# A state-space scan moved from the projection stage into the gate and up products of a fused layer, with its inputs kept in DRAM

## What was changed

The projection no longer scans. Each unit of xp is stored to DRAM in f32 through GpSimd's queue, from 10 rotating buffers; ScalarE's copy of a unit waits for the store of the unit ten before it. dt is stored to DRAM as well, and the 80 selection products go. Their work moves to the gate and up groups of pairs 2 to 21, four pieces of a scan to a pair: SyncE's queue loads xp, and dt by broadcast over 64 partitions for each head; ScalarE takes the exponential in place; VectorE scans two pieces ahead of each group's own work; GpSimd's queue stores the result. There are two buffers for xp and two for dt. The normalised tile has two buffers instead of one, and dt's products run two units later than before. The core of the diff:

```diff
+NXP = 10
+NBF = 8
+NPC = 5
+NV = NE * NPC
+FIRST_PAIR = 2
+PC0 = (0, 256, 768, 1280, 1792)
+PCL = (256, 512, 512, 512, 512)
...
+def batches(i):
+    b = 2 * (i - FIRST_PAIR)
+    return (b, b + 1) if 0 <= b < NV // 2 else ()
...
-    sel_in = nc.dram_tensor("sel_in", [64, NE * P], BF16, kind="ExternalInput").ap()
     y_out = nc.dram_tensor("y_out", [TR, DM], F32, kind="ExternalOutput").ap()
 
+    xp_scr = nc.dram_tensor("xp_scr", [NE, P, T], F32, kind="Internal").ap()
+    dt_scr = nc.dram_tensor("dt_scr", [32, T], F32, kind="Internal").ap()
...
+    xp = [at(f"xp{i}", 163840 + 2048 * i, [P, QW], F32) for i in range(NXP)]
+    xpbf = [at(f"xpbf{i}", 184320 + 1024 * i, [P, QW], BF16) for i in range(NBF)]
...
+    xs_b = [at(f"xs{i}", 202752 + 2048 * i, [P, QW], F32) for i in range(2)]
+    as_b = [at(f"as{i}", 206848 + 2048 * i, [P, QW], F32) for i in range(2)]
...
     def pe_dt(ch, et):
         for si, (seg, ln) in enumerate(SEGS[ch]):
             u = unit(ch, et, si)
             TE.wait_ge(s_xpb, u + 1)
             if et == 0 and seg >= 2:
-                TE.wait_ge(s_spz, seg)
-            b = 6 if seg == 0 else 7
+                TE.wait_ge(s_spz, seg - 1)
+            b = 6 + seg % 2
             TE.matmul(ps[0:32, b * 512:b * 512 + ln], wdt_s[:, et * 32:(et + 1) * 32],
-                      bf_slot(ch, et, seg, ln),
+                      xpbf[u % NBF][:, 0:ln],
                       start=(et == 0), stop=(et == NE - 1)).then_inc(s_dt, 1)
...
-    def pe_sel(ch, u):
-        n = len(SEGS[ch])
-        et, si = (u - U0[ch]) // n, (u - U0[ch]) % n
-        seg, ln = SEGS[ch][si]
-        if et == 0:
-            TE.wait_ge(s_dtr, seg + 1)
-        if u == 0:
-            TE.wait_ge(s_spz, 1)
-        if u >= 1:
-            TE.wait_ge(s_a, u)
-        c0 = 0 if seg == 0 else 256
-        TE.matmul(bank(6, ln), sel[64:128, et * P:(et + 1) * P], dthl[64:128, c0:c0 + ln],
-                  start=True, stop=True).then_inc(s_sel, 1)
...
-                        if kt == NK - 1:
-                            inst.then_inc(s_xp, 1)
-                        if ch and et == 0 and kt == 7:
-                            pe_dt(ch - 1, 15)
-                        if ch and et >= 2 and kt % 4 == 3 and (et - 2) * 4 + kt // 4 < n_sel:
-                            pe_sel(ch - 1, U0[ch - 1] + (et - 2) * 4 + kt // 4)
-                for e2 in range(et):
-                    if dt_after(ch, e2) == et:
-                        pe_dt(ch, e2)
+                    inst.then_inc(s_xp, 1)
+                if et >= 2:
+                    pe_dt(ch, et - 2)
+                elif ch:
+                    pe_dt(ch - 1, 14 + et)
...
-                        if g == 0 and k == 0 and h == 0 and kt == 7:
-                            pe_dt(3, 15)
-                        if g == 0 and 2 <= k <= 5 and kt % 4 == 3:
-                            pe_sel(3, 64 + 4 * (k - 2) + 2 * h + kt // 4)
+                        if g == 0 and k == 0 and kt == 7:
+                            pe_dt(3, 14 + h)
...
-            if ch:
-                AC.wait_ge(s_ys[et], 16 * ch)
-            dst = xpw[:, et * 256:(et + 1) * 256] if seg == 0 else xp[et][:, :]
-            AC.activation(out=dst, in_=bank(u % 4, ln), func=AF.Copy).then_inc(s_xpe, 1)
...
+    def act_a(v):
+        et, pc = v // NPC, v % NPC
+        AC.wait_ge(s_va[v % 2], 32 * (v // 2 + 1))
+        AC.activation(out=as_b[v % 2][:, 0:PCL[pc]], in_=as_b[v % 2][:, 0:PCL[pc]], func=AF.Exp,
                       scale=negA_s[:, et:et + 1]).then_inc(s_a, 1)
...
+            if g % 2 and batches(i):
+                act_a(2 * batches(i)[0])
+                act_a(2 * batches(i)[0] + 1)
...
+            if g % 2 and batches(i):
+                act_a(2 * batches(i)[1])
+                act_a(2 * batches(i)[1] + 1)
...
+        VE.tensor_add(out=zd[seg % 2][:, 0:ln], in0=zr[:, 0:ln],
+                      in1=zl[:, 0:ln]).then_inc(s_dtr, 1)
...
+    def dve_scan(v):
+        et, pc, sl = v // NPC, v % NPC, v % 2
+        ln = PCL[pc]
+        VE.wait_ge(s_a, v + 1)
+        VE.wait_ge(s_vx[sl], 16 * (v // 2 + 1))
+        if pc:
+            VE.wait_ge(s_scan, v)
+            init = state[:, et:et + 1]
+        else:
             init = 0.0
-        elif seg == 1:
-            VE.wait_ge(s_scan, u)
-            init = xpw[:, et * 256 + 255:et * 256 + 256]
-        else:
-            init = state[:, et:et + 1]
-        inst = VE.tensor_tensor_scan(out=buf, data0=a_b[u % 2][:, 0:ln], data1=buf, initial=init,
+        inst = VE.tensor_tensor_scan(out=xs_b[sl][:, 0:ln], data0=as_b[sl][:, 0:ln],
+                                     data1=xs_b[sl][:, 0:ln], initial=init,
                                      op0=ALU.mult, op1=ALU.add)
-        if 1 <= seg <= 3:
+        if pc < NPC - 1:
             vchain(inst)
-            inst = VE.tensor_copy(out=state[:, et:et + 1], in_=xp[et][:, 511:512])
+            inst = VE.tensor_copy(out=state[:, et:et + 1], in_=xs_b[sl][:, ln - 1:ln])
...
+                if g % 2 and batches(g // 2):
+                    dve_scan(2 * batches(g // 2)[0])
+                    dve_scan(2 * batches(g // 2)[0] + 1)
+                elif g % 2 == 0 and batches(g // 2 - 1):
+                    dve_scan(2 * batches(g // 2 - 1)[1])
+                    dve_scan(2 * batches(g // 2 - 1)[1] + 1)
...
+    def pool_xp(ch):
         for et in range(NE):
-            n = len(SEGS[ch])
-            GP.wait_ge(s_scan, U0[ch] + et * n + n)
-            GP.dma_start(out=ys_scr[ch, :, et, :], in_=xp[et][:, :]).then_inc(s_ys[et], 16)
-            if ch == 3 and et == 7:
-                for e2 in range(4):
-                    GP.wait_ge(s_ys[e2], ys_done)
-                pool_w(1)
+            for si, (seg, ln) in enumerate(SEGS[ch]):
+                u = unit(ch, et, si)
+                GP.wait_ge(s_xpe, u + 1)
+                GP.dma_start(out=xp_scr[et, :, PC0[seg]:PC0[seg] + ln],
+                             in_=xp[u % NXP][:, 0:ln]).then_inc(s_xps[u % NXP], 16)
+            if ch and et == 5:
+                pool_dt(SEGS[ch - 1][0][0])
+            if ch == 1 and et == 8:
+                pool_dt(1)
+
+    def pool_dt(seg):
+        ln = PCL[seg]
+        GP.wait_ge(s_dtr, seg + 1)
+        if seg:
+            GP.wait_ge(s_dts, 16 * seg)
+        GP.dma_start(out=dt_scr[:, PC0[seg]:PC0[seg] + ln],
+                     in_=zd[seg % 2][:, 0:ln]).then_inc(s_dts, 16)
+
+    def pool_ys(v):
+        et, pc, sl = v // NPC, v % NPC, v % 2
+        if pc:
+            GP.wait_ge(s_scan, v + 1)
+            GP.dma_start(out=ys_scr[pc - 1, :, et, :], in_=xs_b[sl][:, :]).then_inc(s_ys[sl], 16)
...
+        pool_xp(0)
+        pool_xp(1)
+        pool_xp(2)
...
+        pool_xp(3)
+        for sl in range(NXP):
+            GP.wait_ge(s_xps[sl], 16 * xp_stores(sl))
+        pool_w(1)
+        pool_dt(4)
+        pool_w(2)
+        pool_w(3)
...
+            if g % 2 and batches(g // 2):
+                pool_ys(2 * batches(g // 2)[0])
+                pool_ys(2 * batches(g // 2)[0] + 1)
+            elif g % 2 == 0 and batches(g // 2 - 1):
+                pool_ys(2 * batches(g // 2 - 1)[1])
+                pool_ys(2 * batches(g // 2 - 1)[1] + 1)
+            if g + 2 < NG:
+                pool_w(g + 2)
...
+    def sp_v(v):
+        et, pc, sl = v // NPC, v % NPC, v % 2
+        c0, ln = PC0[pc], PCL[pc]
+        if v >= 2:
+            SY.wait_ge(s_scan, v - 1)
+            if ys_stores(v, sl):
+                SY.wait_ge(s_ys[sl], 16 * ys_stores(v, sl))
+        SY.dma_start(out=xs_b[sl][:, 0:ln], in_=xp_scr[et, :, c0:c0 + ln]).then_inc(s_vx[sl], 16)
+        for hd in range(2):
+            SY.dma_start(out=as_b[sl][64 * hd:64 * hd + 64, 0:ln],
+                         in_=dt_scr[2 * et + hd:2 * et + hd + 1, c0:c0 + ln].broadcast_to([64, ln])
+                         ).then_inc(s_va[sl], 16)
...
+            if batches(i):
+                if i == FIRST_PAIR:
+                    for sl in range(NXP):
+                        SY.wait_ge(s_xps[sl], 16 * xp_stores(sl))
+                    SY.wait_ge(s_dts, 16 * 5)
+                    sp_v(0)
+                    sp_v(1)
+                sp_v(2 * batches(i)[1])
+                sp_v(2 * batches(i)[1] + 1)
...
+            if batches(i + 1) and i >= FIRST_PAIR:
+                sp_v(2 * batches(i + 1)[0])
+                sp_v(2 * batches(i + 1)[0] + 1)
```

More of the change, by code:

```diff
@@ L3 @@
 import numpy as np
-import ml_dtypes
 import concourse.bass as bass
@@ L56, with ys_stores, xp_stores @@
 NB = 14
-ST_AT = ((5, 7, 9, 11), (6, 8, 9, 11), (5, 7, 9, 11), ())
-NM_AT = ((6, 8, 10, 12), (7, 9, 11, 12), (6, 8, 10, 12), ())
-TR_AT = ((8, 10, 12, 14), (10, 12, 13, 14), (8, 10, 12, 14), ())
+ST_AT = ((5, 7, 9, 11), (5, 7, 9, 11), (5, 7, 9, 11), ())
+NM_AT = ((6, 8, 10, 12), (6, 8, 10, 12), (6, 8, 10, 12), ())
+TR_AT = ((8, 10, 12, 14), (8, 10, 12, 14), (8, 10, 12, 14), ())
+NXP = 10
[8 more added lines that the diff above has]
+    return (b, b + 1) if 0 <= b < NV // 2 else ()
```

(161 more changed lines are left out.)

## The program it belongs to

```python
xn = layernorm(x)                                  # x: 4 x 4096 x 2048
# state-space part
xp = xn @ W_in.T
dt = softplus(xp @ W_dt.T + b_dt)                  # 32 heads of 64 channels
a  = exp(dt[..., None] * -exp(log_A))
ys[t] = a[t] * ys[t-1] + xp[t]                     # along the sequence
y_ssm = ys @ W_out.T
# feed-forward part, int8 weights
fuse = silu((xn @ w_gate) * s_gate) * ((xn @ w_up) * s_up)
y_ffn = (fuse @ w_down) * s_down
out = x + y_ssm + y_ffn
```

## The kernel as it stood

| | before |
|---|---|
| time, median of 3 runs | 3038.95 us |
| lowest, highest | 3033.22, 3368.87 us |
| span of the profiled execution, slowest core | 3032.1 us |
| the profiled execution's own time | not given apart; the lowest of the three times, 3033.22 us, is the nearest to its span |
| spans of the 8 cores | 3018.9 to 3032.1 us |
| TensorE busy | 2905.1 us (96%) |
| VectorE, ScalarE busy | 1530.3 us, 443.8 us |

### Profiler output for the unedited kernel

How to read it: one execution, slowest core, us unless ns; L and a number is a source line. 1 busy time by engine, 2 the same in 40 slices (tenths; PEclk the granted TensorE clock), 3 DMA queues, 4 the chain that set the end, 5 groups by cost and what they waited for, 6 DMA issues and landing times.

```text
span 3032.1 us, 34749 instructions; the slowest of 8 cores (3018.9 to 3032.1 us)
## 1 busy us (share of the span) xinstructions
PE 2905.1 (96%) x13504; PEld 1306.5 (43%) x13504; DVE 1530.3 (50%) x1710; ACT 443.8 (15%) x528; POOL 88.8 (3%) x169
## 2 busy tenths in 40 slices
PE   4978988999999999999999999979999999999999
PEld 3523333444444444444444444434444444444444
DVE  3345566656565665656566565623211455514544
ACT  3333422121211112121111212100000000000000
POOL 1010001000000000000000000000000000000000
PEclk9988999999999999999999999999999999999999
DMA  9313214243343424334342433489977688976875
GB/s 208 91 25 81 49 21 101 67 90 82 75 92 79 91 66 91 79 78 91 80 91 66 90 77 80 90 193 239 266 241 256 238 279 266 290 265 238 284 252 172
DMA packets 201120, 425.33 MB, mean 140 GB/s; under 512 B 10432, under 2 KB 133440, under 8 KB 180608
## 3 DMA queue, kind: packets, MB, share of 16 engines
q1 hardware_dynamic: 175664, 313.92, 38.5%
q0 software_dynamic: 25296, 109.19, 13.3%
HBM read 297.38 MB, written 100.66 MB: 131 GB/s over the span
## 4 chain that ended last, share of the span: by engine, by line
PE 92%; DVE 4%; DMA 2%; issue 1%; ACT 1%; DVEq 0%; SPq 0%; ACTq 0%
PE ps L362 51%; PE ps L419 25%; PE ps L296 7%; PE ps L393 6%; DVE xp L598 2%; DMA xt<-x_full 1%; DMA xb<-x_full 1%; PE ps L261 1%; PE ps L240 1%; ACT ab L471 0%; PE ps L276 0%; ACT xn L437 0%; DVE stat L540 0%; DVE xpbf L571 0%; DVE B L714 0%
## 5 line engine op out<-in xcount | busy, mean ns | idle before, releaser
L419 PE MATMUL ps<-B,F 128*128 128x512 bf16 x3584 | 775.7, 380 | 5.9 <-DVE B L714 5.9
L362 PE MATMUL ps<-X,wop 128*128 128x512 f16 x3072 | 685.1, 379 | 1.1 <-ACT ab L471 1.1
L419 PEld LDWEIGHTS ps<-B,F 128*128 128x128 bf16 x3584 | 350.9, 98 | 430.5 <-issue 9.0
L362 PEld LDWEIGHTS ps<-X,wop 128*128 128x128 f16 x3072 | 300.0, 98 | 363.6 <-issue 3.0
L296 PE MATMUL ps<-X,win 128*128 128x512 f16 x1024 | 256.1, 399 | 0.0
L393 PE MATMUL ps<-wo,ysT 128*128 128x512 bf16 x1024 | 224.6, 383 | 19.5 <-DMA wo<-woT 14.5
L362 PE MATMUL ps<-SA,wop 128*128 128x512 f16 x1024 | 233.3, 381 | 4.8 <-DVE wop L620 4.8
L362 PE MATMUL ps<-X,wr 128*128 128x512 f16 x1024 | 232.0, 379 | 0.0
L362 PE MATMUL ps<-SD,wop 128*128 128x512 f16 x1024 | 232.0, 379 | 0.0
L362 PE MATMUL ps<-SC,wr 128*128 128x512 f16 x1024 | 231.5, 379 | 0.0
L648 DVE TENSOR_TENSOR s4b<-s4b,ps 128x1024 f32<-128x1024 f32 x64 | 78.2, 1221 | 263.0 <-PE ps L362 263.0
(11 more groups left out here) (92 smaller groups left out, 1776.6 us busy)
## 6 DMA issues: line engine op xcount, KB each, us to landing
F<-f_scr SPq DMA_DIRECT2D x56, 2048.0 KB, 9.9
wr<-wgu POOLq DMA_DIRECT2D x64, 1024.0 KB, 5.5
f_scr<-fop SPq DMA_DIRECT2D x32, 1792.0 KB, 13.8
raw<-wd SPq DMA_DIRECT2D x80, 512.0 KB, 10.5
xb<-x_full SPq DMA_DIRECT2D x18, 1024.0 KB, 6.2
xt<-x_full SPq DMA_DIRECT2D x64, 256.0 KB, 8.1
r_scr<-ot SPq DMA_DIRECT2D x64, 256.0 KB, 6.6
B<-wd POOLq DMA_DIRECT2D x16, 1024.0 KB, 14.1
```

Of the source, the lines that this page charges most:

```text
L362: inst = TE.matmul(bank(bk + h), lhs[:, kt, :], rhs[:, kt, h * 512:(h + 1) * 512], start=bool(first) and kt == 0, stop=(kt == 7), skip_gro ...
L419: inst = TE.matmul(bank(tp), Ft[:, kt, off:off + P], B_b[b % 2][kt // 16][:, kt % 16, :], start=(kt == 0 and st not in (1, 3, 5)), stop=(k ...
```

## Expected

TensorE was taken to bound the kernel, waiting only in the projection stage while scans run beside it. The sum was 3039 - 95 - 11 + 17 + 3 = 2953 us, range 2925 to 2990.

## Timing with the edit

The kernel now needs 3.0% less time.

| | before | after |
|---|---|---|
| ratio after to before, 95% interval | | 0.970 (0.961 to 0.979) |
| lowest of 7 runs | 3033.22 us | 2935.29 us |
| median of 7 runs | 3076.58 us | 2993.78 us |
| span of a core at full clock, profiled execution | 3020.1 us (core 1) | 2917.3 us (core 6) |

A forecast was written before the change was run, and what follows sets the result against it.

The forecast's parts named there:

- the price in chunk 0: Chunk 0 of the projection: first xp store behind sixteen weight loads lands at 105 to 110 us, stalling TensorE 17 us.
- The gain of the projection: Chunks 1 to 3: 48 units at 3.88 us plus eight transposed tiles make 194 instead of 289 us, 95 us gained.
- The mechanism as told: Chunks 1 to 3: the chain runs through the scans and the dt copies queued behind them on VectorE.
- Group 0: Group holding the last scans: 41.0 us falls to 30 us without scans and selections, operand-sum waits staying; 11 us gained.
- The price in the groups: Gate and up groups: moved scans add about 2 x 1.6 us of VectorE to a group; 3 us allowed in all.
- The way to no gain: Pairs with scans: late broadcast loads delay ScalarE's copies, holding TensorE 6 us in each of 20 pairs; 3073 us.

## Looking back

### Why the prediction was right, and where a term was off

The forecast was 2953 us, 2925 to 2990, from a kernel of 3039 us. The lowest run after is 2935.29 us, and the ratio, 0.970 (0.961 to 0.979), is a gain of 3.0%. Most of the 18 us between forecast and lowest run comes from one mis-sized term, the price in chunk 0, and from the start of the sum at the median of 3039 us, where the lowest run before took 3033.22 us.

**The main cause.** The kernel became faster because TensorE no longer waits, runs selections or falls to the lower clock in chunks 1 to 3 of the projection: 94.5 of the 102.8 us between the traced cores. While the scans ran beside the projection, every scan needed a selection product of TensorE, an exponential of ScalarE and a scan of VectorE, in turn, and TensorE's own next step, the dt product, stood behind them. Leaving exactly this chain out of the old kernel brought chunks 1 to 3 of the projection from 288.05 to 193.66 us; the change brings them to 193.56 us, and the whole kernel ran at 0.965 (0.963 to 0.968) of its time without the chain.

**The gain of the projection.** Forecast: 95 us, from 48 units at the undisturbed pace of 3.88 us and 8 us of transposes, against 289 us measured. Measured: 94.5 us. The pace was read where no scan was active, and it held for all 48 units, because nothing else in VectorE's or ScalarE's work comes near TensorE's: VectorE is busy for 74.5 of the 193.56 us.

**The mechanism as told was too narrow.** The prediction put the waits down to scans and copies queued on VectorE. With the scan instructions alone taken out, the projection still took 256.84 us and TensorE still waited 27.9 us for copies; the scans' own time is 31 of the 94.5 us. With all of the work kept but scans and dt products moved one unit apart, it took 242.17 us. The largest part that came back with all work in place, 46 us, was thus lost because the two engines waited for each other once a unit. The sum did not suffer, since it went by the pace without any of it.

**Group 0.** Forecast 41 to 30 us; measured 41.07 to 29.97 us, the wait of 4.8 us for VectorE's operand sums staying as it was.

**The price in chunk 0, mis-sized.** The step was: the first store of xp stands behind all sixteen weight loads, lands at 105 to 110 us, and stalls TensorE for 17 us. The mechanism is there and the size is not. GpSimd's instructions in the changed kernel, core 6, show the store's issue; ScalarE's timeline shows the copy that waits for its buffer:

```profile
49.43 0.56 POOL L783 DMA_DIRECT2D xp_scr<-xp  x1 [18.94 <-ACT xp L433]
```

```profile
90.03 0.38 ACT L433 ACTIVATE xp<-ps 128x256 f32<-128x256 f32 x1 [15.63 <-DMA xp_scr<-xp]
```

and TensorE's:

```profile
85.11 0.50 PE L269 MATMUL ps<-xpbf,wdt_s 128*32 128x256 bf16 x2
90.56 3.57 PE L289 MATMUL ps<-Xw,win 128*128 128x256 f16 x16 [4.96 <-ACT xp L433]
93.93 4.43 PE L289 MATMUL ps<-X,win 128*128 128x512 f16 x16
```

The store landed 40.5 us after its issue, at 90 us, where the median of these stores in the first 150 us is 4.5 us. TensorE ran out of banks at 85.6 us and stood for 5.0 us on this core, 7.8 and 9.2 us on cores 0 and 7, then ran two units partly at the lower clock. The error was to take the DMA share of 0.90, a mean over 50 to 100 us, for weight loads that go on behind 100 us. They end before: the sixteen loads of core 6 after (issued at 22.0 to 29.8 us), and GpSimd's queue (q0) and SyncE's (q1), which fetches the tiles of x, from 50 to 90 us (packets, MB, share of the 16 DMA engines):

```profile
L816 POOL DMA_DIRECT2D win<-winT x16: 531/592/655, 22.0 to 29.8; - x16
...
DMA to landing us min/median/max: 9.1/40.2/59.7
```

```profile
q0 software_dynamic: 1998, 7.10, 98.0%
q1 hardware_dynamic: 98, 0.67, 5.0%
```

The last load, issued at 29.8 us, landed 59.7 us later, at 89.5 us, and the store right behind it. The Trainium skill (DMA: Bandwidth & Descriptors, Queues, rings and completion order) says of the rings of SyncE's and ScalarE's queues that an engine consumes descriptors in ring order; this store on GpSimd's queue agrees: it landed at 90 us, behind the last of the loads issued before it, at 89.5 us. The kernel before shows the same: its last load landed at 92.4 us (core 5, issued at 32.5 us, 59.9 us to landing), and from 90 to 100 us GpSimd's queue took only 10.4% of the engines.

On core 6 chunk 0 took 103.0 us from its first product of xp to chunk 1 (45.20 to 148.18 us), against 95.4 us on core 1 before (49.53 to 144.95 us): 7.6 us more, and with that in place of 17 us the sum would have been 2944 us. The stretch from the start grew by 3.2 us only, since the first product of xp starts 4.3 us earlier after the change. The sum did not hold this; what brings it about was not tested.

**The price in the groups.** Forecast 3 us; measured 1.9 us against the kernel before and 1.2 us against the one without scan work, both less than the 5.7 us by which this stretch differs between cores of the kernel before. VectorE's idle time at the start of an even group, 2.13 us before, is gone, but by the group's third step it waits for TensorE again, 2.24 us: the delay was taken up before TensorE came to need it.

**The way to no gain.** It was that late broadcast loads hold up ScalarE's copies, 6 us a pair. All waits of TensorE in the groups with scans come to 0.8 to 1.8 us on cores 0, 6 and 7; a dt load lands a median 5.3 us after its issue, with most of a group of 24 us to do it in.

### What to carry to other kernels

Read the price of a stage from its own undisturbed pace, not from the busy time of the engine named in its waits: 48 x 3.88 us and 8 us of transposes gave the gain to within 1 us, where the scans' busy time alone explained a third. When two engines take turns once a unit, first move the hand-over by a unit (here 46 us of 288 us with all work in place), and move the work elsewhere if more is needed; a stage whose bottleneck hardly waits for the helper is the place, and there the scans with their trip through DRAM cost no more than a few microseconds. The first store placed behind a long row of loads on one queue landed only when that row was done (90 us, the last load 89.5 us), so give such stores buffers for that time; another queue for them was not tried.

### What the runs showed of the hardware

Behind waits of 3.2 to 3.6 us TensorE came back at the lower clock level (1.89 instead of 1.04 us for four products); with the projection's 49.9 us of waits went 22 us more for the same 768 products of xp (196.2 instead of 174.0 us). Adding 99 us of scan work to VectorE in the groups (906.24 to 1005.47 us busy) and raising the DMA share there from 0.34 to 0.46 left TensorE's busy time as it was: 1525.02 and 1525.09 us.
